# The mixture-of-experts stage: all experts on all tokens, or tokens sorted by expert first

**Profile.** One profiled execution on the slowest core, in us unless ns is written; L12 is line 12 of the kernel. 1 busy time (PEld: TensorE's weight loads), 2 busy tenths in 40 slices (PEclk: granted clock), 3 DMA queues, 4 the chain that ended last, 5 costly groups with the idle time before them and its releaser, 6 DMA issues. The chain is left out here.

```text
span 7089.8 us, 153477 instructions
## 1 busy us (share of the span) xinstructions
PE 5269.5 (74%) x51100; PEld 3020.4 (43%) x51100; DVE 5405.9 (76%) x10078; ACT 3475.3 (49%) x4879; POOL 2891.1 (41%) x2616
## 2 busy tenths in 40 slices
PE   4777777777777765887778888799985656777790
PEld 1222222222222223565545555467664545666440
DVE  3999999999999984897845555477768975888444
ACT  3555556555555543565622222244445644777550
POOL 5333333434333313665600000155543335988543
PEclk8998888888888877998989999899997877999995
DMA  1111111111111112211110000000001111222343
GB/s 40 40 43 41 42 40 42 40 42 38 44 41 42 41 42 79 55 46 41 36 36 13 13 13 14 24 19 17 16 12 38 31 44 50 73 73 73 107 143 99
DMA packets 567447, 316.48 MB, mean 45 GB/s; under 512 B 60697, under 2 KB 557532, under 8 KB 566556
## 3 DMA queue, kind: packets, MB, share of 16 engines
q1 hardware_dynamic: 556700, 304.49, 15.5%
q10 hardware_dynamic: 7680, 3.15, 0.2%
q0 software_dynamic: 2560, 2.63, 0.1%
HBM read 169.59 MB, written 52.43 MB: 31 GB/s over the span
## 5 line engine op out<-in xcount | busy, mean ns | idle before, releaser
L1363 ACT ACTIVATE mb_dA<-ps,mb_a_neg 128x1024 f32<-128x1024 f32 x1008 | 1123.4, 1115 | 772.9 <-PE ps L1133 675.9
L1707 DVE TENSOR_TENSOR mb_m<-mb_dA,ps 128x512 f32<-128x512 f32 x2016 | 1284.1, 676 | 29.2 <-PE ps L1148 17.4
L1715 DVE TENSOR_TENSOR ps<-mb_m,ps 128x512 f32<-128x512 f32 x1984 | 1272.1, 684 | 41.8 <-PE ps L1148 41.5
L1148 PE MATMUL ps<-mb_ur,mb_bl 64*128 64x256 bf16 x4032 | 446.3, 305 | 525.1 <-DVE mb_m L1707 517.9
L1160 PE MATMUL ps<-mb_m,mb_cz 128*32 128x256 f32 x8064 | 732.9, 440 | 4.1 <-DVE mb_m L1707 3.1
L1148 PEld LDWEIGHTS ps<-mb_ur,mb_bl 64*128 64x128 bf16 x4032 | 121.6, 97 | 1063.1 <-DVE mb_m L1707 1000.1
L1133 PE MATMUL ps<-mb_ur,mb_sel 64*128 64x256 bf16 x4032 | 449.3, 306 | 122.1 <-ACT mb_dA L1363 97.2
L2400 DVE TENSOR_TENSOR mo_gu<-mo_gate,ps 128x512 f32<-128x512 f32 x288 | 195.6, 684 | 368.6 <-ACT mo_gate L2320 368.6
L2320 ACT ACTIVATE mo_gate<-ps 128x512 f32<-128x512 f32 x288 | 170.3, 597 | 537.3 <-PE ps L2261 537.2
L2260 PE MATMUL ps<-mo_hT,mo_wg 128*128 128x512 f32 x576 | 318.8, 637 | 128.3 <-DVE mo_gu L2400 128.3
L1133 PEld LDWEIGHTS ps<-mb_ur,mb_sel 64*128 64x128 bf16 x4032 | 154.0, 102 | 411.7 <-ACT mb_dA L1363 263.6
(11 more groups left out here) (452 smaller groups left out, 12889.4 us busy)
## 6 DMA issues: line engine op xcount, KB each, us to landing
mb_ur<-mb_pc SPq DMA_DIRECT2D x768, 64.0 KB
mb_bl<-mb_pc SPq DMA_DIRECT2D x576, 64.0 KB
ef_w<-in_ef_w SPq DMA_DIRECT2D x35, 514.5 KB
ea_wqk<-in_ea_wqk SPq DMA_DIRECT2D x70, 129.0 KB
ea_wvo<-in_ea_wvo SPq DMA_DIRECT2D x70, 128.5 KB, 2.2
ea_x<-hidden SPq DMA_DIRECT2D x280, 32.0 KB, 2.0
ea_ln_rows<-in_ea_ln SPq DMA_DIRECT2D x70, 128.0 KB, 3.0
pairs<-ea_y SPq DMA_DIRECT2D x70, 128.0 KB, 2.6
```

The source lines that it names most:

```text
L1148: mm = nc.tensor.matmul(ps[:, UB + 2 * (t % 2) + g, 256 * pl:256 * pl + 256], bl[k, j % 2, tl, 128 * pl:128 * pl + 128], ur[k, j % 2, tl], ...
L1363: nc.scalar.activation(dA[:, t % RING].rearrange("p (g n) -> p g n", g=2), ps[:, DT:DT + 2, :], ACT.Exp, scale=a_neg[:, 0:1]).then_inc(dA_ ...
L1707: nc.vector.tensor_tensor(m[:, t % RING, half], dA[:, t % RING, half], ps[:, UB + 2 * ((t - 1) % 2) + g, :], ALU.mult).then_inc(m_ready.se ...
L1715: nc.vector.tensor_tensor(u, m[:, t % RING, 512 * g:512 * g + 512], u, ALU.add).then_inc(h_ready.sem, 1)
```

**Timings so far.**

| what | us |
|---|---|
| median of 3 runs | 7091.52 (7090.75 to 7101.0) |
| the profiled execution's own time | 7091.58 |
| its span | 7089.8 |
| mixture stage: first weight load issued | 3549.2 |
| mixture stage: first vector work | 3563.37 |
| mixture stage: last layer norm's scale on GpSimd starts | 4513.08 |
| that scale: two operations on GpSimd | 0.20 and 1.01 |

**Reference program.**

```python
h2 = rmsnorm(X, norm2_w).reshape(B * S, d)
logits = h2 @ router_w
probs = jax.nn.softmax(logits, axis=-1)
topw, topi = jax.lax.top_k(probs, TOP_K)                  # TOP_K = 2 of 8
topw = jax.nn.softmax(topw, axis=-1)
combine = jnp.sum(jax.nn.one_hot(topi, N_EXPERTS, dtype=h2.dtype) * topw[..., None], axis=1)
shared = swiglu(h2, sh_gate, sh_up, sh_down)              # silu(x @ gate) * (x @ up) @ down
gate = jnp.einsum('td,edf->etf', h2, e_gate)
up = jnp.einsum('td,edf->etf', h2, e_up)
eout = jnp.einsum('etf,efd->etd', jax.nn.silu(gate) * up, e_down)
spec = jnp.einsum('etd,te->td', eout, combine)
moe_out = (shared + spec).reshape(B, S, d)
return X + moe_out
```

**Modification.** The mixture stage becomes three stages. The first (`moe_sort`) normalises all tokens, writes them back to DRAM, computes the router for all of them at once, and works out where each of the 16384 pairs of token and expert goes: every expert gets whole blocks of 512 rows, 39 blocks at most. The list of tokens by row is built by 128 products of one-hot matrices summed in PSUM. The second (`moe_experts`) goes over the 39 blocks: it fetches the block's 512 tokens by index (four indirect DMAs from GpSimd) and its expert's weights by a register, runs one gated unit and stores the rows. The third (`moe_join`) runs the shared unit on the 16 chunks, fetches each token's two results by index (eight indirect DMAs per chunk), and adds and normalises. The three are unrolled, where the old stage was a loop. The host arranges the weights per expert.

```diff
+def moe_sort(nc, sems, ps, dram, kept, x_in, xn_out):
...
+        def load(i):
+            sp.wait_ge(xn_ready.sem, xn_ready.at(i - 4))
+            sp.dma_start(x[:, i % 4], tiles_of(x_in, i, 4)).then_inc(x_loaded.of(i % 4), 16)
+        def store(i):
+            sp.wait_ge(xn_ready.sem, xn_ready.at(i))
+            sp.dma_start(tiles_of(xn_out, i, 4), xn[:, i % 4]).then_inc(xn_stored.of(i % 4), 16)
...
+            store(i)
+            if i + 4 < CHUNKS:
+                load(i + 4)
...
+        pe.wait_ge(step_done.sem, step_done.at(0, RUN))
+        nc.tensor.matmul(ps[:, 0, 0:E], before[:], row_sum[:], start=True, stop=True)
+        nc.tensor.matmul(ps[:, 0, E:2 * E], ones[:], row_sum[:], start=True, stop=True).then_inc(ranked.sem, 1)
+        for n in range(PAIRS // GROUP):
+            pe.wait_ge(low_ready.sem, low_ready.at(n))
+            pe.wait_ge(high_ready.sem, high_ready.at(n))
+            for k in range(GROUP):
+                mm = nc.tensor.matmul(ps[:, 1, 0:MOE_TILES], low_one[:, n % 2, k], high_id[:, n % 2, k],
+                                      start=n == 0 and k == 0, stop=n == PAIRS // GROUP - 1 and k == GROUP - 1)
+            mm.then_inc(joined.sem, 1)
...
+        def step(ins):
+            count[0] += 1
+            ins.then_inc(step_done.sem, 1)
+            dve.wait_ge(step_done.sem, step_done.at(0, count[0]))
...
+        def pick(src, top, onehot):
+            step(nc.vector.reduce_max(top[:], src[:], AX.X))
+            step(nc.vector.tensor_tensor(cand[:], src[:], wide(top[:]), ALU.is_equal))
+            step(nc.vector.tensor_tensor(cand[:], cand[:], each_tile(order[:]), ALU.mult))
+            step(nc.vector.reduce_max(r1[:], cand[:], AX.X))
+            step(nc.vector.tensor_tensor(onehot[:], cand[:], wide(r1[:]), ALU.is_equal))
...
+        for i in range(CHUNKS):
+            square_means(i)
...
+        dve.wait_ge(logits_done.sem, logits_done.at(CHUNKS - 1))
+        logits = ps[:, 7, :].rearrange("p (t e) -> p t e", e=E)
+        step(nc.vector.reduce_max(r1[:], logits, AX.X))
+        step(nc.vector.tensor_tensor(lg[:], logits, wide(r1[:]), ALU.subtract))
...
+        pick(pr, m1, one[0])
+        step(nc.vector.scalar_tensor_tensor(pr[:], one[0][:], -4.0, pr[:], ALU.mult, ALU.add))
+        pick(pr, m2, one[1])
...
+        step(nc.vector.tensor_tensor(now.rearrange("p e t -> p t e"), one[0][:], one[1][:], ALU.add))
+        for k in range(6):
+            src, dst = run[k % 2], run[1 - k % 2]
+            s = 1 << k
+            step(nc.vector.tensor_tensor(dst[:, :, 32:], src[:, :, 32:], src[:, :, 32 - s:96 - s], ALU.add))
...
+        for r in range(2):
+            step(nc.vector.tensor_tensor(cand[:], lg[:], one[r][:], ALU.mult))
+            step(nc.vector.reduce_sum(slot[:, r], cand[:], AX.X))
...
+        for n in range(PAIRS // GROUP):
+            r, t = divmod(GROUP * n, TILES)
+            if n >= 2:
+                dve.wait_ge(joined.sem, joined.at(n - 2))
+            for k in range(GROUP):
+                ins = nc.vector.tensor_scalar(low_one[:, n % 2, k], iota[:, 0:128], lo[:, r, t + k:t + k + 1], None,
+                                              ALU.is_equal)
+            ins.then_inc(low_ready.sem, 1)
+            for k in range(GROUP):
+                ins = nc.vector.tensor_scalar(high_id[:, n % 2, k], iota[:], hi[:, r, t + k:t + k + 1],
+                                              token[:, t + k:t + k + 1], ALU.is_equal, ALU.mult)
+            ins.then_inc(high_ready.sem, 1)
...
+        dve.wait_ge(joined.sem, joined.at(PAIRS // GROUP - 1))
+        step(nc.vector.tensor_copy(tokens[:], ps[:, 1, 0:MOE_TILES]))
+def moe_experts(nc, sems, ps, dram, kept, xn_in, y_out):
...
+        def load(i):
+            sp.wait_ge(down_done.sem, down_done.at(i - DEEP))
+            sp.sem_inc(passed.sem, 1)
+            e = sp.value_load(expert[0:1, i:i + 1], min_val=0, max_val=7)
+            sp.dma_start(w[:, i % DEEP], dram["mx_w"][bass.ds(e, 1)].rearrange("a p n -> p (a n)")).then_inc(
+                e_loaded.of(i % DEEP), 16)
+        def store(i):
+            sp.wait_ge(y_ready.sem, y_ready.at(i))
+            sp.dma_start(tiles_of(y_out, i, 4), y[:, i % 4]).then_inc(y_stored.of(i % 4), 16)
...
+    def _(pool):
+        for i in range(CHUNKS):
+            if i >= DEEP:
+                pool.wait_ge(xT_done.sem, xT_done.at(i - DEEP))
+            for t in range(4):
+                nc.gpsimd.indirect_dma_start(
+                    tk[:, i % DEEP, t], None, xn_rows,
+                    bass.IndirectOffsetOnAxis(ap=tokens[:, 4 * i + t:4 * i + t + 1], axis=0)).then_inc(
+                        fetched[i % DEEP], 16)
...
+        def turn(i):
+            pe.wait_ge(fetched[i % DEEP], 64 * (i // DEEP + 1))
+            pe.wait_ge(xT_ready.sem, xT_ready.at(i - 1))
...
+                mm = nc.tensor.transpose(ps[:, 6, 128 * t:128 * t + 128], tk[:, i % DEEP, t], ident[:])
+            mm.then_inc(xT_done.sem, 1)
+        def gate_up(i, f):
+            pe.wait_ge(xT_ready.sem, xT_ready.at(i))
+            pe.wait_ge(gu_ready.sem, gu_ready.at(i - 1, f + 1))
+            if f == 0:
+                pe.wait_ge(e_loaded.of(i % DEEP), e_loaded.at(i, i % DEEP))
+            nc.tensor.matmul(ps[:, 2 * f, :], w[:, i % DEEP, 128 * f:128 * f + 128], tT[:, i % 2], start=True,
+                             stop=True)
+            nc.tensor.matmul(ps[:, 2 * f + 1, :], w[:, i % DEEP, 256 + 128 * f:384 + 128 * f], tT[:, i % 2],
+                             start=True, stop=True).then_inc(gu_done.sem, 1)
...
+        turn(0)
+        for i in range(CHUNKS + 1):
+            if i < CHUNKS:
+                gate_up(i, 0)
+            if i + 1 < CHUNKS:
+                turn(i + 1)
+            if i < CHUNKS:
+                gate_up(i, 1)
+            if i >= 1:
+                down(i - 1)
...
+        def multiply(i, f):
+            dve.wait_ge(gate_ready.sem, gate_ready.at(i, f + 1))
+            dve.wait_ge(down_done.sem, down_done.at(i - 2))
+            nc.vector.tensor_tensor(gu[:, i % 2, f], gate[:, f], ps[:, 2 * f + 1, :], ALU.mult).then_inc(
+                gu_ready.sem, 1)
+        def take_y(i):
+            dve.wait_ge(down_done.sem, down_done.at(i))
+            dve.wait_ge(y_stored.of(i % 4), y_stored.at(i - 4, i % 4))
+            nc.vector.tensor_copy(y[:, i % 4].rearrange("p t d -> p (t d)"), ps[:, 4 + i % 2, :]).then_inc(
+                y_ready.sem, 1)
+def moe_join(nc, sems, ps, dram, kept, x_skip, x_in, y_in, x_out):
...
+        def load(i):
+            sp.wait_ge(added.sem, added.at(i - DEEP))
+            sp.dma_start(x[:, i % DEEP], tiles_of(x_in, i, 4)).then_inc(x_loaded.of(i % DEEP), 16)
+            sp.dma_start(skip[:, i % DEEP], tiles_of(x_skip, i, 4)).then_inc(x_loaded.of(i % DEEP), 16)
...
+        def fetch(i):
+            if i >= DEEP:
+                pool.wait_ge(added.sem, added.at(i - DEEP))
+            for r in range(2):
+                for t in range(4):
+                    n = 4 * i + t
+                    nc.gpsimd.indirect_dma_start(
+                        part[:, i % DEEP, r, t], None, y_rows,
+                        bass.IndirectOffsetOnAxis(ap=rows[:, r, n:n + 1], axis=0)).then_inc(fetched[i % DEEP], 16)
+        def scale(i):
+            pool.wait_ge(tailed.sem, tailed.at(i))
...
+        fetch(0)
+        fetch(1)
...
+        for i in range(CHUNKS):
+            if i + 2 < CHUNKS:
+                fetch(i + 2)
+            scale(i)
...
+        def start_sum(i):
+            dve.wait_ge(x_loaded.of(i % DEEP), x_loaded.at(i, i % DEEP))
+            dve.wait_ge(y_ready.sem, y_ready.at(i - 2))
+            nc.vector.tensor_tensor(acc[:, i % 2], x[:, i % DEEP], skip[:, i % DEEP], ALU.add).then_inc(
+                summed.sem, 1)
+            dve.wait_ge(down_done.sem, down_done.at(i))
+            dve.wait_ge(summed.sem, summed.at(i, 1))
+            out = ps[:, 4 + i % 2, :].rearrange("p (t d) -> p t d", t=4)
+            nc.vector.tensor_tensor(acc[:, i % 2], acc[:, i % 2], out, ALU.add).then_inc(summed.sem, 1)
+        def add_parts(i):
+            dve.wait_ge(fetched[i % DEEP], 128 * (i // DEEP + 1))
+            dve.wait_ge(summed.sem, summed.at(i))
+            for r in range(2):
+                for t in range(4):
+                    n = 4 * i + t
+                    ins = nc.vector.scalar_tensor_tensor(acc[:, i % 2, t], part[:, i % DEEP, r, t],
+                                                         gates[:, r, n:n + 1], acc[:, i % 2, t], ALU.mult, ALU.add)
+                ins.then_inc(added.sem, 1)
+                dve.wait_ge(added.sem, added.at(i, r + 1))
...
+        for i in range(CHUNKS + 2):
+            if i < CHUNKS:
+                multiply(i, 0)
+                multiply(i, 1)
+            if i >= 2:
+                finish(i - 2)
+            if 1 <= i <= CHUNKS:
+                start_sum(i - 1)
+                add_parts(i - 1)
+                means(i - 1)
```

(219 more changed lines are left out.)

387 lines of the change are left out of this document (210 added, 177 removed).

**Predicted.** The prediction took TensorE to bound the old stage, with 144 gated units cut to 55. Stages of 180 + 236 + 186 = 602 us for 965 gave 6730 us, raised to 6750 for dearer gathers; range 6660 to 6890 us.

**Outcome.** The kernel now needs 4.7% less time.

| | before | after |
|---|---|---|
| median, us | 7091.14 (7088.49 to 7101.0) | 6758.91 (6752.26 to 6766.85) |
| the profiled execution's own time, us | 7091.58 | 6766.85 |
| its span, us | 7089.8 | 6765.1 |
| ratio of the times, 95% interval | | 0.9527 [0.9516, 0.9539] |

The time falls by 332 us, to 9 us above the predicted 6750. Positions in the two traces give the parts. The stage of before ran from 3549.2 to the last store's issue at 4515.5, 966 us; the three stages of after run from 3549.6 to 4172.6, 623 us, so 343 us less. The attention stage behind them then takes 813.6 us (4179.7 to 4993.3) where it took 792.5 (4522.7 to 5315.2), and about 20 us are given back there. The rest of the program takes the same time to within a few us. The profiled execution of after was the slowest of its four, so the two traces are 325 us apart where the medians are 332.

A forecast was written before the change was run, and what follows sets the result against it.

The forecast's parts named there:

- TensorE bounds the old stage: Old mixture stage: TensorE sets the pace, busy 773 of 900 us, with VectorE at 463 and GpSimd at 35.
- Sort: First new stage: 55 us of chunk passes, 30 us serial chain, some 85 us one-hot operations; with ends, 180 us.
- The serial chain on VectorE: Sort stage: TensorE waits for about 28 operations at 0.68 us and 35 narrow ones at an estimated 0.25 us, 30 us.
- The reading pass: Sort stage: reading and writing 16 chunks of 0.52 MB each, 3.4 us a chunk at 154 GB/s, 55 us.
- the 256 one-hot operations: Sort stage, VectorE: operations of 128 and 156 elements at about 0.34 us each, some 85 us.
- Experts: Second new stage: 39 blocks at 5.8 us each and 10 us of start, 236 us.
- The block's price: Expert stage: TensorE at most 5.8 us a block, from four products of 0.63 us, eight and four transposes of 0.27 us.
- Join: Third new stage: GpSimd is the limit; 176 us for the chunks and 10 us of start, 186 us.
- GpSimd at 11 us a chunk: Join stage: eight gathers at 1.23 us plus 1.2 us for the scale, against about 9 us on VectorE.
- A gather at 1.23 us: Expert and join stages: priced as a plain GpSimd DMA, 0.54 us busy and 0.69 us issue.
- the rival: Both gather stages: at 3 us of GpSimd, 284 gathers take 852 us, total about 7190 us; chance of slower 0.06.
- The 20 us that the forecast put on top of its sum: Whole kernel: likeliest time put at 6750 us instead of 6730, since gathering 128 scattered rows should cost more than a plain DMA.

**Why the prediction was nearly right: its terms missed both ways.**

The main cause of the 332 us is that TensorE, which set the pace of the old stage, runs 55 gated units of 512 tokens instead of 144. With the old kernel cut to 3 units a chunk, 96 units fewer, the time fell by 507 us, 5.3 us a unit; by that price, an estimate, the 89 dropped units are worth about 472 us. Sorting, gathering and their waits give back about 130 us in the stage (966 to 623 us, 343 less), and 10 to 20 us more are lost in the stage behind.

- **That TensorE bounds the old stage: held.** Its matmuls were busy 773 of 900 us, and taking its units away shortened the stage. Not in full, though: with a third of the units the stage had 436 us of steady work with TensorE at 302, so the next limits (VectorE at 264, and waits) come soon.
- **Sort, forecast 180 us: 141.** The serial chain on VectorE (27 for 30) was sized well, though no row stood behind the 0.25 us for its narrow operations, which ran mostly at 0.17 to 0.29. The reading pass came out at 51 for 55 by luck: the forecast had 3.4 us of DMA a chunk and no start, but the first chunk's router products ended 15 us into the stage, and then TensorE, busy 36.00 of 36.00 us at a granted clock of 0.50, took 2.45 us a chunk. The mis-sized term is the 256 one-hot operations: 62 us for 85. The forecast priced each at the mean length of a similar operation, 0.34 us; back to back they overlap, and busy time over count is 0.22 and 0.29 us. The row that it took the 0.34 us from has 11.2 us busy for 40 operations, 0.28 us each.
- **Experts, forecast 236 us: 267.** The block's price came out, 5.8 forecast, 5.9 measured ((3960.1 − 3735.7) / 38), but from terms that missed both ways. The forecast took one matmul record of 0.63 us for a whole product of 128x512; the trace has two records for each (156 at one line for 78 products), starting 0.43 us apart, so 0.86 us. And it took 0.27 us, a record's length, for each small product, where eight have 16 records 0.11 us apart and the four transposes one each. Four times 0.86, 16 and 4 times 0.11 are 5.7 us, and with plain loads from GpSimd most blocks are 5.66 us apart. What failed is the start, taken at 10 us: the first result came after 42. GpSimd issues the gathers of four blocks ahead, 16 x 1.25 = 20 us, and while such a stream runs TensorE's signals can come late. With two blocks ahead the first result came after 27.5 us and the kernel took 6741.29 us, 18 less; with plain loads from GpSimd it came after 23, so 13 of the 32 us that the forecast lacked are there without a gather.
- **Join, forecast 186 us: 207.** GpSimd at 11 us a chunk held (8 x 1.25 + 1.2 = 11.2 us; a chunk's adds start (4165.5 − 3998.8) / 15 = 11.1 us after those of the chunk before). The miss is again the start, 34 us to the first add of a fetched row instead of 10 (16 with plain loads from GpSimd): three chunks of gathers, 24 x 1.25 = 30 us, run ahead of it, and an add whose operands were ready at 3980 started at 3998.8, when they were done.
- **A gather at 1.23 us: right by luck.** The forecast took 0.54 us of a plain GpSimd DMA and 0.69 us of issue seen in the last stages of the program. In this kernel a plain load of GpSimd goes out every 0.53 us; a gather has 0.945 us busy and 0.30 us of issue, 1.25 us. The index thus costs more than twice the plain load, and the rival (3 us a gather, slower than before) was wrong.
- **The stage behind, left out of the sum: about 20 us in the profiled execution, 11 by the medians** (343 less in the stage, 332 in the whole). Its work is the same, but its first 410 us ran at a granted TensorE clock of 0.87 instead of 0.93, and had 3038 matmul records instead of 3212 (before, then after):

```profile
4523.00:4933.00 410.00, 355.12 (x3212) 262.61 (x3212) 279.57 (x433) 171.71 (x242) 210.78 (x128) 0.93 0.08 23
4180.00:4590.00 410.00, 356.68 (x3038) 264.48 (x3042) 266.63 (x411) 163.06 (x229) 198.04 (x120) 0.87 0.08 23
```

In the other runs the same stretch goes with its clock too: 3110 records at 0.89 with plain loads from GpSimd, 3030 at 0.87 with plain loads from SyncE, 3136 at 0.91 with the indices in order. What sets that clock isn't shown. It doesn't follow the join ahead of it, which ran at 0.76 with the gathers and at 0.88, 0.89 and 0.74 in those three runs: of the four, the highest clock here (0.91) came behind the lowest there (0.74).

What the gathers cost is known from replacing them: with plain GpSimd loads of the same size the kernel took 6655.65 us, 103 less. By positions in the two traces, 19 us lie in the start of the experts, 17 in their blocks (5.90 to 5.47 us), 18 in the start of the join, and 51 in its chunks (11.1 to 7.7 us). Two things differ between these runs: 26 of 110 waiting operations were late with gathers and none with plain loads, and GpSimd spends 1.25 us on a gather and 0.535 on a load. The chunks of the join fit the second (11.2 us of GpSimd, against VectorE's 7.2 us busy a chunk, 115/16); in the starts both act, and how much is whose was not separated. With the loads on SyncE the time was 6668.77 us, with indices in order 6746.08 us: the indexed form is what costs, not the addresses.

In short, the new stage took 623 us for a forecast sum of 602: the two starts added 56, the sort stage took off 39, and 4 are ends and rounding. The 20 us that the forecast put on top of its sum, for a gather dearer than a plain DMA, happen to cover what was lost in the stage behind, which it hadn't thought of. That the total came within 9 us of the forecast is luck as much as sizing.

The Trainium skill, page "Perfetto Trace Analysis", section "GPSIMD Engine Instruction", advises timing GpSimd's instructions by the spacing of consecutive starts and not by the span reported. The trace agrees: a gather's span is 0.945 us and its spacing 1.25.

The same page of the Trainium skill, section "Identifying the Most-Contended Engine", says that matmul busy time misleads because matmuls are pipelined. The trace agrees, with a mean matmul record of 0.63 us beside starts 0.43 us apart; that VectorE's small operations overlap in the same way is shown by this trace (353 ns long, 0.29 us each).

**What to carry to other kernels.**

Dropping work on the engine that sets the pace pays by the price of a unit in a run that drops some, here 5.3 us, and what routes the smaller work must be priced stage by stage, starts included: a queue of gathers issued ahead is a start-up time, and a shorter one (two blocks instead of four) brought the first result 14 us sooner here and the end 18. Take the pace of small operations from busy time over count, or from start to start, never from the mean length, count how many records one product leaves in the trace, and don't carry an issue gap from one stage to another. Where an operation waits long for something that the profile shows done, look at what else ran until it was let go, and replace that by a plain form of the same size.

**What the runs showed of the hardware that was not expected.**

- While GpSimd issues DMAs by index one after the other, TensorE's signals come late to ScalarE, VectorE and GpSimd, up to 18.7 us at the join's start (91 of its 183 recorded signals over 0.15 us, none of 332 of the other engines), and, in the two places shown above, let through together 1.9 and 2.8 us after the end of the stream's last gather. With plain DMAs from GpSimd (156 and 128 of them, the same bytes) or from SyncE there is none, in 110 cases each. Indices in order change little (28 of 110 late, against 26). Why is open.
- A DMA by index of 128 rows of 512 B occupies GpSimd for 0.945 us and the next starts 1.25 us after it; for a plain load of the same 64 KB it is 0.544 and 0.535 us (the loads of the expert stage).
- With the plain loads issued by GpSimd the experts took 232 us, with SyncE, which issues weights and stores there too, 245. Why isn't shown.
